# A transformer layer on one core: feed-forward tiles of 384 tokens in place of 360, and three steps of a layer norm moved

## The edit

The parts have 128 rows, so a tile has 384 tokens: 18 such tiles and a last one of 288 in three parts of 96 (`part_rows`). All loads, stores, vector operations and matmuls take their sizes from it. The loop runs 8 times in place of 9, and one more tile is written out by itself behind it. To fit, `b2_row` and `sums` lie in the odd half of `res`, and the first load of x into that half waits until `b2_row` has been added. In the second layer norm two moments are taken at f = 0 and the third at f = 1, the roots at f = 2, and the norm at f = 3; the fourth transposed part is taken at f = 15, by ScalarE and VectorE alike.

```diff
-SUB = 120
+SUB = 128
 SUBS = 3
 TT = SUB * SUBS
-NT = TOKENS // TT
+NT = -(-TOKENS // TT)
+LAST_SUB = (TOKENS - (NT - 1) * TT) // SUBS
...
+def part_rows(t):
+
+    return LAST_SUB if isinstance(t, int) and t == NT - 1 else SUB
...
-        b2_row = sb("b2_row", [SUB, D])
-        sums = sb("sums_sb", [P, NH * TOKENS // P])
...
+        b2_row = res[:, 1, 0]
+        sums = res[:, 1, 1, 0:NH * TOKENS // P]
...
-        TAKEN = [[]] * TURN_AT + [[0, 1], [2, 3]] + [[]] * (FC - TURN_AT - 2)
+        TAKEN = [[]] * TURN_AT + [[0, 1], [2], [3]] + [[]] * (FC - TURN_AT - 3)
+
+        MOMENTS = [[0, 1], [2]] + [[]] * (FC - 2)
...
-            with eng.Fori(0, (NT - 2) // 2) as u:
+            with eng.Fori(0, (NT - 3) // 2) as u:
                 body(u * 2 + 1, u, 1, True, True)
                 body(u * 2 + 2, u + 1, 0, True, True)
-            body(NT - 1, (NT - 1) // 2, 1, True, False)
-            tail(NT - 1, 1)
+            body(NT - 2, (NT - 2) // 2, 1, True, True)
+            body(NT - 1, (NT - 1) // 2, 0, True, False)
+            tail(NT - 1, 0)
...
                     if has_next:
+                        if not has_prev:
+                            sp.wait_ge(rows_added, 1)
                         load_x(t + 1, u + e, 1 - e)
...
-                            if f < SUBS:
-                                moments(t * 2, 1 - e, f)
-                            if f == SUBS:
+                            for s in MOMENTS[f]:
+                                moments(t * 2, t - 1, 1 - e, s)
+                            if f == 2:
                                 inverse_roots(t * 2)
-                                normalise(1 - e, normed2)
+                            if f == 3:
+                                normalise(t - 1, 1 - e, normed2)
...
+                    n = SUBS * part_rows(t)
                     for k in range(KC):
                         for x, w in ((0, 0), (1, 0), (0, 1)):
-                            mm = nc.tensor.matmul(h_ps[:, f % 2, 0:TT], w1[w][:, k, f * P:(f + 1) * P], parts_t[e][x][:, k, :],
+                            mm = nc.tensor.matmul(h_ps[:, f % 2, 0:n], w1[w][:, k, f * P:(f + 1) * P], parts_t[e][x][:, k, 0:n],
                                                   start=(k + x + w == 0), stop=(k == KC - 1 and w == 1))
...
-                            mm = nc.tensor.matmul(y_ps[0:SUB, s, :], h_t[x][:, f % 2, s * SUB:(s + 1) * SUB], w2[w][:, f, :],
+                            mm = nc.tensor.matmul(y_ps[0:m, s, :], h_t[x][:, f % 2, s * m:(s + 1) * m], w2[w][:, f, :],
                                                   start=(f + x + w == 0), stop=(f == FC - 1 and x == 1))
```

More of the change, by code:

```diff
@@ L924, in tiles, with scale_and_shift @@
             body(0, 0, 0, False, True)
-            with eng.Fori(0, (NT - 2) // 2) as u:
+            with eng.Fori(0, (NT - 3) // 2) as u:
                 body(u * 2 + 1, u, 1, True, True)
                 body(u * 2 + 2, u + 1, 0, True, True)
-            body(NT - 1, (NT - 1) // 2, 1, True, False)
-            tail(NT - 1, 1)
-        def scale_and_shift(eng, ops, n, e, g_row, b_row, done):
+            body(NT - 2, (NT - 2) // 2, 1, True, True)
+            body(NT - 1, (NT - 1) // 2, 0, True, False)
+            tail(NT - 1, 0)
+        def scale_and_shift(eng, ops, t, n, e, g_row, b_row, done):
+            m = part_rows(t)
             for s in range(SUBS):
-                ops.tensor_tensor(res[:, e, s], res[:, e, s], g_row[:, :], ALU.mult).then_inc(scaled, 1)
+                ops.tensor_tensor(res[0:m, e, s], res[0:m, e, s], g_row[0:m, :], ALU.mult).then_inc(scaled, 1)
             eng.wait_ge(scaled, n * SUBS + SUBS)
             for s in range(SUBS):
-                i = ops.tensor_tensor(res[:, e, s], res[:, e, s], b_row[:, :], ALU.add)
+                i = ops.tensor_tensor(res[0:m, e, s], res[0:m, e, s], b_row[0:m, :], ALU.add)
             i.then_inc(done, 1)
@@ L952, in load_context @@
                     sp.sem_inc(sp_passed, 1)
-                    sp.dma_start(c_raw[:, c % 2], dram["ctx"][c * P:(c + 1) * P, bass.ds(t * TT, TT)])\
+                    w = SUBS * part_rows(t)
+                    sp.dma_start(c_raw[:, c % 2, 0:w], dram["ctx"][c * P:(c + 1) * P, bass.ds(t * TT, w)])\
                       .then_inc(ctx_landed[c % 2], 16)
                     for i in range(2):
-                        sp.dma_start(c_inv[i * DK:(i + 1) * DK, c % 2],
-                                     dram["inverse"][2 * c + i:2 * c + i + 1, bass.ds(t * TT, TT)].to_broadcast([DK, TT]))\
+                        sp.dma_start(c_inv[i * DK:(i + 1) * DK, c % 2, 0:w],
+                                     dram["inverse"][2 * c + i:2 * c + i + 1, bass.ds(t * TT, w)].to_broadcast([DK, w]))\
                           .then_inc(ctx_landed[c % 2], 16)
@@ L962, in load_x @@
                     sp.wait_ge(out_stored[e], u * 16)
-                    sp.dma_start(res[:, e], dram["x"][bass.ds(t * TT, TT), :].rearrange("(s p) n -> p s n", p=SUB))\
+                    m = part_rows(t)
+                    sp.dma_start(res[0:m, e], dram["x"][bass.ds(t * TT, SUBS * m), :].rearrange("(s p) n -> p s n", p=m))\
                       .then_inc(x_landed[e], 16)
@@ L972, in front @@
                 def front(t, u, e):
-                    sp.dma_start(sums[:, :], dram["sums"].rearrange("h (a n) -> (h a) n", a=P // NH)).then_inc(sums_landed, 16)
+                    sp.dma_start(sums, dram["sums"].rearrange("h (a n) -> (h a) n", a=P // NH)).then_inc(sums_landed, 16)
                     load_weights(0)
-                    for row, name in ((bo_row, "b_o"), (g1_row, "ln1_g"), (be1_row, "ln1_b"), (g2_row, "ln2_g"),
-                                      (be2_row, "ln2_b"), (b2_row, "b2")):
-                        sp.dma_start(row[:, :], dram[name].to_broadcast([SUB, D])).then_inc(rows_landed, 16)
+                    for row, name in ((bo_row[:, :], "b_o"), (g1_row[:, :], "ln1_g"), (be1_row[:, :], "ln1_b"),
+                                      (g2_row[:, :], "ln2_g"), (be2_row[:, :], "ln2_b"), (b2_row, "b2")):
+                        sp.dma_start(row, dram[name].to_broadcast([SUB, D])).then_inc(rows_landed, 16)
                     for col, name in ((b1_col, "b1"), (g1_col, "ln1_g_col"), (be1_col, "ln1_b_col")):
@@ L982, in front @@
                     sp.wait_ge(inverted, 1)
-                    sp.dma_start(dram["inverse"].rearrange("h (a n) -> (h a) n", a=P // NH), sums[:, :])\
+                    sp.dma_start(dram["inverse"].rearrange("h (a n) -> (h a) n", a=P // NH), sums)\
                       .then_inc(inverse_stored, 16)
@@ L996, in store @@
                     sp.wait_ge(ready, n)
-                    sp.dma_start(dram["out"][bass.ds(t * TT, TT), :].rearrange("(s p) n -> p s n", p=SUB), res[:, e])\
+                    m = part_rows(t)
+                    sp.dma_start(dram["out"][bass.ds(t * TT, SUBS * m), :].rearrange("(s p) n -> p s n", p=m), res[0:m, e])\
                       .then_inc(out_stored[e], 16)
@@ L1012, in _ @@
                 tiles(sp, front, body, tail)
-                sp.wait_ge(out_stored[0], NT // 2 * 16)
+                sp.wait_ge(out_stored[0], (NT + 1) // 2 * 16)
                 sp.wait_ge(out_stored[1], NT // 2 * 16)
@@ L1018, in divide_context, with bias_x @@
                 def divide_context(t, e):
+                    w = SUBS * part_rows(t)
                     for c in range(KC):
                         pool.wait_ge(ctx_landed[c % 2], (t * 2 + (c // 2 + 1)) * 48)
-                        nc.gpsimd.tensor_tensor(c_raw[:, c % 2], c_raw[:, c % 2], c_inv[:, c % 2], ALU.mult).then_inc(divided, 1)
+                        nc.gpsimd.tensor_tensor(c_raw[:, c % 2, 0:w], c_raw[:, c % 2, 0:w], c_inv[:, c % 2, 0:w], ALU.mult).then_inc(divided, 1)
                         pool.wait_ge(ctx_hi, t * KC + (c + 1))
-                        nc.gpsimd.tensor_tensor(parts_t[e][1][:, c], c_raw[:, c % 2], parts_t[e][0][:, c].bitcast(F32),
+                        nc.gpsimd.tensor_tensor(parts_t[e][1][:, c, 0:w], c_raw[:, c % 2, 0:w], parts_t[e][0][:, c, 0:w].bitcast(F32),
                                                 ALU.subtract).then_inc(ctx_split, 1)
-                def bias_x(u, e):
+                def bias_x(t, u, e):
+                    m = part_rows(t)
                     pool.wait_ge(x_landed[e], (u + 1) * 16)
                     for s in range(SUBS):
-                        nc.gpsimd.tensor_tensor(res[:, e, s], res[:, e, s], bo_row[:, :], ALU.add).then_inc(x_biased, 1)
+                        nc.gpsimd.tensor_tensor(res[0:m, e, s], res[0:m, e, s], bo_row[0:m, :], ALU.add).then_inc(x_biased, 1)
                 def body(t, u, e, has_prev, has_next):
@@ L1037, in body @@
                         pool.wait_ge(normed2, t * SUBS)
-                        scale_and_shift(pool, nc.gpsimd, t * 2, 1 - e, g2_row, be2_row, out_ready)
+                        scale_and_shift(pool, nc.gpsimd, t - 1, t * 2, 1 - e, g2_row, be2_row, out_ready)
```

(69 more changed lines are left out.)

## The program it belongs to

```python
attn_out = _layer_norm(ctx @ w_o + b_o + x_seq, ln1_g, ln1_b)
h = jax.nn.gelu(attn_out @ w1 + b1, approximate=False)   # 512 -> 2048
ff = h @ w2 + b2                                         # 2048 -> 512
out = _layer_norm(ff + attn_out, ln2_g, ln2_b)
```

## The kernel as it stood

| what | value |
|---|---|
| time, median of 3 runs (range) | 3708.99 us (3707.09 to 3711.73) |
| profiled execution: time, span | 3716.0 us, 3714.3 us |
| TensorE busy over the span | 3399.3 us (92%) |
| VectorE, ScalarE, GpSimd busy | 1939.4, 1709.4, 1937.9 us |
| granted TensorE clock, mean | 0.981 |
| last attention matmul, first feed-forward matmul | at 2111.07 and 2161.12 us of the span |

### Profiler output for the unedited kernel

How to read it: one execution, slowest core, us unless ns; L and a number is a source line. 1 busy time by engine, 2 the same in 40 slices (tenths; PEclk the granted TensorE clock), 3 DMA queues, 4 the chain that set the end, 5 groups by cost and what they waited for, 6 DMA issues and landing times. The chain is left out here.

```text
span 3714.3 us, 49872 instructions
## 1 busy us (share of the span) xinstructions
PE 3399.3 (92%) x16274; PEld 2695.8 (73%) x16274; DVE 1939.4 (52%) x3088; ACT 1709.4 (46%) x2243; POOL 1937.9 (52%) x1158
## 2 busy tenths in 40 slices
PE   1699999999999999999999669999999999999998
PEld 0576766766767767667677458888888888888887
DVE  1366566665674666656747534444344434444343
ACT  1267466565674665746746532332233322332232
POOL 0277577575775775857757643334334333334331
PEclk9999999999999999999999879999999999999999
DMA  4454354353453453534434431111111111111110
GB/s 127 93 122 105 87 117 126 72 142 74 98 124 90 105 140 72 142 74 98 121 87 100 105 116 33 36 41 38 46 32 40 40 48 32 34 41 37 46 32 16
DMA packets 127098, 290.30 MB, mean 78 GB/s; under 512 B 33968, under 2 KB 58800, under 8 KB 125816
## 3 DMA queue, kind: packets, MB, share of 16 engines
q1 hardware_dynamic: 121140, 268.85, 29.5%
q10 hardware_dynamic: 5776, 19.17, 1.9%
HBM read 163.52 MB, written 35.96 MB: 54 GB/s over the span
## 5 line engine op out<-in xcount | busy, mean ns | idle before, releaser
L467 POOL TENSOR_TENSOR p_lo<-probs,p_hi 120x900 fp32r<-120x900 f32 (+1 forms) x512 | 1088.1, 2140 | 485.2 <-ACT p_hi L540 372.2
L623 DVE CUSTOM_DVE_ANT_0 st<-st,bias 120x900 f32<-120x900 f32 x512 | 562.6, 1105 | 344.9 <-PE st L725 341.2
L638 DVE TENSOR_TENSOR probs<-st,bias 120x900 f32<-120x900 f32 (+1 forms) x512 | 558.3, 1091 | 217.5 <-PE st L748 130.5
L1090 ACT ACTIVATE g<-h_ps,b_col 128x360 f32<-128x360 f32 x320 | 179.5, 561 | 1023.2 <-PE h_ps L1271 1023.2
L537 ACT ACTIVATE probs<-probs 120x900 f32<-120x900 f32 (+1 forms) x512 | 486.1, 949 | 247.3 <-DVE probs L638 244.8
L1168 DVE TENSOR_TENSOR h_lo<-g,h_hi 128x360 fp32r<-128x360 f32 x320 | 190.7, 596 | 750.4 <-ACT h_hi L1095 750.4
L540 ACT ACTIVATE p_hi<-probs 120x900 fp32r<-120x900 f32 (+1 forms) x512 | 490.5, 958 | 49.2 <-ACT probs L537 3.0
L1271 PE MATMUL h_ps<-parts_hi,w_hi 128*128 128x360 f32 x1280 | 418.3, 327 | 4.9 <-issue 4.9
L1271 PE MATMUL h_ps<-parts_hi,w_lo 128*128 128x360 f32 x1280 | 419.3, 328 | 0.0
L1271 PE MATMUL h_ps<-parts_lo,w_hi 128*128 128x360 f32 x1280 | 416.8, 326 | 0.0
L1285 PE MATMUL y_ps<-w_hi,h_hi 128*120 128x512 f32 x960 | 386.5, 403 | 17.4 <-DVE h_lo L1168 17.4
(11 more groups left out here) (99 smaller groups left out, 5394.9 us busy)
## 6 DMA issues: line engine op xcount, KB each, us to landing
bias<-skew SPq DMA_DIRECT2D x256, 210.9 KB, 4.8
w_qk<-qk_weights SPq DMA_DIRECT2D x64, 512.0 KB, 6.0
q_hi<-q_hi SPq DMA_DIRECT2D x128, 225.0 KB, 3.9
x_lo<-x_t SPq DMA_DIRECT2D x32, 450.0 KB, 6.8
k_hilo<-k_padded SPq DMA_DIRECT2D x64, 225.0 KB, 2.8
k_hi<-k_padded SPq DMA_DIRECT2D x64, 225.0 KB, 4.6
k_hilo<-qk_lo SPq DMA_DIRECT2D x64, 225.0 KB, 4.6
q_lom<-qk_lo SPq DMA_DIRECT2D x64, 225.0 KB, 5.0
```

What stands on the lines that cost most here:

```text
L467: nc.gpsimd.tensor_tensor(p_lo[0:m, s % LO_RING], probs[0:m, s % FULL_RING], p_hi[0:m, s % HI_RING].bitcast(F32), ALU.subtract).then_inc(l ...
L623: nc.vector.tensor_tensor_reduce(a, a, window(h, TILE, top), 1.0, -3e38, ALU.add, ALU.max, maxima[:, t:t + 1]).then_inc(maxed, 1)
L638: nc.vector.tensor_tensor(halves(probs[0:m, s % FULL_RING, :]), ring[HELD["S", s]][0:m, :, 0:HALF], window(h, m, top), ALU.add).then_inc(b ...
```

## A guess before measuring

TensorE was taken to bound the feed-forward: 41.4 us of dropped matmuls, 14 for the wait behind roots and norm and 1.5 for the dropped tile, less 3, gave 54 us, so 3655 us. The range was 3643 to 3669 us.

## On the chip

New time over old: 0.9858, so faster.

| what | before | after |
|---|---|---|
| time, median of 4 runs (range) | 3710.36 us (3707.09 to 3715.37) | 3658.64 us (3652.95 to 3662.57) |
| ratio, 95% interval | | 0.9858 (0.984 to 0.9876) |
| profiled execution: time, span | 3716.0, 3714.3 us | 3652.95, 3651.2 us |
| last attention matmul in the span | 2111.07 us | 2105.14 us |
| from there to the end: the feed-forward | 1603.2 us | 1546.1 us |

The kernel became faster by 51.7 us in the medians. The spans differ by 63.1 us, but 5.9 of these lie ahead of the feed-forward, in attention code that the change does not touch. In the seven kernels profiled for this study, all with that same attention code, its last matmul began anywhere from 2103.4 to 2112.2 us. So the feed-forward alone, 57.1 us shorter, is the better measure of what the change did, though it is read from one execution of each kernel.

The account below looks back on a forecast made before the run.

Parts of the forecast that it names:

- The main cause: Feed-forward on TensorE: 19 tiles in place of 20 drop one tile's narrowing and projecting matmuls of 512 columns, saving 41.4 us.
- The second cause: Second layer norm: spreading roots and norm over two steps ends TensorE's wait behind them at f = 3, saving 14 us.
- 41.4 us of dropped matmuls: Narrowing and projection in the feed-forward: one tile fewer saves 16 x 2.07 + 3 x 2.76 = 41.4 us.
- The widening's pace at 384 columns: Widening matmuls in the feed-forward: 0.175 us each at 384 columns, 630 us in all against 629 to 631 before.
- the wait behind roots and norm: TensorE's wait at f = 3: about 0.5 us of wait and 0.3 of slow start a tile end, 14 us in all.
- the dropped tile: Waits in the feed-forward: having one tile fewer gives another 1.5 us.
- a loss of 3 at the last step and the front: Last-step waits, a little longer for 384 tokens, and the front's longer operations together cost about 3 us.
- The last step's wait: TensorE's wait at a tile's last step: stays, a little longer for 384 tokens; its ending too would give 3643 us.
- The way to slower that was named: Fourth transposed part delays the next tile's first widening over 3.2 us at 18 boundaries, ending at 3715 us; slower: chance 0.03.

## Looking back

### Why the prediction was right, and where a term was mis-sized

**The main cause stands.** The gain comes for the larger part from fewer matmuls of 512 columns: 3384 after the first widening in place of 3564. The forecast was that TensorE bounds the feed-forward, that a narrowing or projecting matmul streams 512 columns however many rows the part has, and that 19 tiles in place of 20 therefore drop one tile's worth of them, while the widening costs the same in total. With the new tile sizes alone the kernel took 3673.92 us against 3708.45: 34.5 us less, where the whole change gave 51.7. The tile also takes GpSimd's and VectorE's work along without a new bound: VectorE is busy for 32.5 of a tile's 77.4 us and GpSimd for 29.3.

**The second cause stands too.** The forecast was that taking the roots at one step and the norm at the next ends the wait behind them. With the moved steps alone the kernel took 3686.54 us against 3708.45, and in the trace of the changed kernel the 37 waits for lower parts (17.4 us) are 3 (1.4 us). Of the 37, 18 stood behind roots and norm; with the sizes alone 16 of these were left, with the moved steps alone none, so it is the steps that ended them. With the new sizes in both, moving the second layer norm's steps took the kernel from 3673.92 to 3653.24 us.

The chip gave 3658.64 us for a forecast of 3655, inside 3643 to 3669. That it came so near is in part luck: the matmuls gave some 7 us less than forecast and the waits some 8 us more.

**The step that missed: 41.4 us of dropped matmuls.** By the paces of both traces the matmuls gave about 34 us. The widening's pace at 384 columns was put at 0.175 us and measured 0.1759, so its total rose by 3 us where nothing was forecast. The rest is that a 512-column matmul, which started every 0.2311 us before, starts every 0.2325 after: for 3384 of them 1.4 ns each are 4.7 us. Neither the number of rows nor the tile's tokens does it: with the old 120 rows and 360 tokens in buffers laid out for 384 it was 0.233, and in the changed kernel's last tile, with 96 rows, it was still 0.2325. What in that layout does it (the distance between rows, or where a buffer begins) was not tried.

**The waits were mis-sized the other way.** About 14 us for the wait behind roots and norm, 1.5 for the dropped tile and a loss of 3 at the last step and the front were forecast, 12.5 in sum; about 21 came between the first widening and the last narrowing. The front did not grow: from the last attention matmul to the first widening it took 73.7 us, for 74.6 before. The last step's wait was to stay and grow a little. It shrank from 0.33 to 0.06 us, though the slow first matmuls behind it stayed (2.36 us for 2.09). Size and steps share in that: it took 0.26 us with the sizes alone and 0.14 with the moved steps alone. That wait depends on GpSimd: VectorE's lower part took 1.12 us there before, 0.83 after, and 0.53 in a run where GpSimd was held back until it was done. In the trace before, all 43 lower parts of over 0.7 us began while a GpSimd operation was in flight, and after the change all 75. The Trainium skill (SBUF — State Buffer, section "SBUF: two separate sides") says that a VectorE instruction with two SBUF inputs and a GpSimd instruction that reads SBUF shut each other out for a whole instruction. The run with GpSimd held back agrees as to the lengthening: a lower part took 0.53 us without and 1.29 with a GpSimd operation beside it.

The wait behind roots and norm, which the moved steps ended, had GpSimd's operations beside it as well. Of the twelve operations on the roots, two took 0.8 us in the kernel before and the others about 0.17. This is the first of the two, on VectorE and then the operation on GpSimd:

```profile
3037.62 0.81 DVE L1139 TENSOR_SCALAR root<-var 120x3 int32<-120x3 int32 x1
```

```profile
3037.42 0.99 POOL L1024 TENSOR_TENSOR parts_lo<-c_raw,parts_hi 128x360 fp32r<-128x360 f32 x1 [2.15 <-ACT parts_hi L1070]
```

Together the two cost some 1.3 us more than at 0.17 each, which is more than the 0.6 us that TensorE waited there. Whether moving GpSimd's operations alone would have ended that wait was not tried.

**The way to slower that was named** was that the fourth transposed part, taken behind the last lower part, holds up the next tile's first widening by over 3.2 us. It did not: after the change the next tile's first widening follows the last narrowing at once (at one boundary the last narrowing matmul starts at 3032.23 us and the widening at 3032.46), and the trace shows TensorE idle ahead of no later widening. What the move did bring is smaller. In two of the changed kernel's tiles, and in six with the moved steps alone, a tile's first lower part takes about 1.3 us and the tile is 0.75 us longer; in a third of the changed kernel's it takes 1.06. One of them, in the changed kernel, on VectorE and then on GpSimd:

```profile
3036.01 1.30 DVE L1194 TENSOR_TENSOR h_lo<-g,h_hi 128x384 fp32r<-128x384 f32 x1 [1.38 <-ACT h_hi L1116]
```

```profile
3035.89 1.01 POOL L1038 TENSOR_TENSOR c_raw<-c_raw,c_inv 128x384 f32<-128x384 f32 x1 [2.96 <-DMA c_inv<-inverse]
```

GpSimd's first division of the next context stands beside it, and the lower part ends 0.41 us after it. The load that this division needs is issued only once the fourth part is done, and with the move undone no tile shows the collision. That gives back most of what the move saves: it saves 0.2 us in most tiles, some 3.3 us in all, and from the first widening to the last narrowing 1.3 us of it are left (1455.1 us, and 1456.4 with the part put back). With this part alone put back to its old step, the kernel took 3653.24 us, which cannot be told from 3658.64 by the intervals of their ratios to the kernel before (0.9824 to 0.986, and 0.984 to 0.9876).

### What to carry to other kernels

Where the bounding engine's instruction has a fixed length whatever the rows of its operand (in the changed kernel 0.2325 us with 96 rows as with 128), filling the rows pays by the instructions saved: 120 to 128 rows took one tile in twenty off the two products that stream 512 columns, and nothing off the one that streams tokens. Count the two kinds apart before summing. And spread a chain of small operations that stands ahead of a hand-over in a queue taken in order over two steps, when each step alone has the slack that both together lack.

### What the runs showed of the hardware that was not expected

The pace of back-to-back 512-column matmuls at a granted clock of 1.00 followed the layout of the buffers: 0.2311 us with buffers for 360 tokens, 0.2325 to 0.233 with buffers for 384, for parts of 96, 120 and 128 rows alike. The Trainium skill (TensorE: Matmul & The Clock Gate, section "Wait — 56ns, not 53.3ns?") puts back-to-back matmuls of N columns at the 2.4 GHz clock at N divided by that clock plus about 2.5 ns, 0.2157 us at 512. Here, where each matmul has a weight load of its own, the starts lie 0.015 to 0.017 us further apart; the measurement decides.

Nine narrowing matmuls behind a wait, even one of 0.06 us, took 2.36 us of the chain in place of 2.09. TensorE's rows in the changed kernel, from the last matmul ahead of such a wait on, show how this is made up:

```profile
3029.81 0.40 PE L1317 MATMUL y_ps<-w_hi,h_lo 128*128 128x512 f32 x1
3030.27 0.50 PE L1317 MATMUL y_ps<-w_hi,h_hi 128*128 128x512 f32 x1
3030.60 0.39 PE L1317 MATMUL y_ps<-w_lo,h_hi 128*128 128x512 f32 x1
3030.83 0.40 PE L1317 MATMUL y_ps<-w_hi,h_lo 128*128 128x512 f32 x1
```

Only the first is slow: 0.33 us to the next start, where the others have 0.23. The other 0.17 us are the overlap of neighbours: a matmul's row reaches that far past the next one's start, and a wait that is counted from its end leaves this out. So ending a short wait is worth about 0.3 us more than the wait's own length, as with the wait behind the norm, which the moved steps took away.
